# Activations of two batches turned by DMA instead of TensorE, and a half-width tile handled in pairs of chunks

## The edit

- Batches 2 and 3: x is normalised on ScalarE (scale and bias of each token), split in place, still with tokens on the partitions, into float16 parts (`x_parts`, 128 x 1024 each), and eight DMA transposes per batch, all on the SyncE queue, write `xn`. `load_x(3)` is issued behind the transposes of batch 2. The TensorE transposes of these batches and their PSUM reads are gone; `queries_keys` of these batches waits for the DMA count `turned`. TensorE now begins the queries of batch b+1 between the scores of batch b.
- GpSimd's `second_sums` waits for the transposes of both batches.
- The half-width tile: VectorE's product and rounding and ScalarE's magnitude and sign run once for two chunks on all 128 partitions. TensorE waits for ScalarE's copy and not for VectorE's product before it reuses a bank. `attn_low` of the last batch moves behind tile 2.
- VectorE's two slices of the difference of chunk 3 (`other_sum`) are cut into steps that stand among other work.
- The flag of tile 2 goes through TensorE (`low_rows`) and VectorE instead of GpSimd.

```diff
         def load_x / sync engine
+            def turn(b):
+                for t in range(TT):
+                    for part, made in enumerate((xhi_ok, xlo_ok)):
+                        sp.wait_ge(made, b * TT + t + 1)
+                        sp.dma_start(xn[:, b, part, :, t * P:(t + 1) * P], x_parts[part][:, t, :],
+                                     transpose=True).then_inc(turned, 16)
-            with sp.Fori(2, B) as b:
-                sp.wait_ge(xt_ready, b * TT)
-                load_x(b)
-            sp.wait_ge(xt_ready, B * TT)
+            sp.wait_ge(xt_ready, 2 * TT)
+            load_x(2)
+            turn(2)
+            load_x(3)
+            turn(3)
...
@@ GpSimd @@
-            pool.wait_ge(xhi_ok, 3 * TT)
-            pool.wait_ge(xlo_ok, 3 * TT)
+            pool.wait_ge(turned, 2 * TURNS)
             for k in range(HK):
                 second_sums(k)
...
@@ TensorE, batch(b), the branch of batches 1 and 2 @@
+                    pe.wait_ge(qk_lo_ok, b * 4 + 4)
+                    scores(b, range(0, 2))
+                    queries_keys(b + 1, [0])
+                    pe.wait_ge(attn_lo_ok, b * DT)
+                    scores(b, range(2, TT))
+                    pe.wait_ge(v_ok, b * TT + TT)
+                    queries_keys(b + 1, range(1, 2 * DT))
...
             for c in range(B):
                 if c >= 2:
-                    pe.wait_ge(inter_ok, c - 1)
+                    pe.wait_ge(silu_ok, c - 1)
...
@@ VectorE @@
+            def split_low(b, tiles):
+                for t in tiles:
+                    dve.wait_ge(xhi_ok, b * TT + t + 1)
+                    nc.vector.tensor_tensor(x_parts[1][:, t, :], x_at[t], x_parts[0][:, t, :],
+                                            ALU.subtract).then_inc(xlo_ok, 1)
...
+            def half_inter(i):
+                dve.wait_ge(silu_ok, 2 * i + 2)
+                nc.vector.tensor_tensor(sig0[:, i, :], sig0[:, i, :], mag[:, i, :], ALU.mult).then_inc(inter_ok, 2)
...
+            half_inter(0)
+            prob_t_low(B - 1)
+            half_quantise(0)
+            low_flags(1, 1, 1)
...
+            other_sum_first(0)
+            half_inter(1)
+            other_sum_first(1)
+            gate_0(1, 0, 1)
+            other_sum_rest(0)
+            half_quantise(1)
...
@@ ScalarE @@
+            def normalise(b, tiles):
+                for t in tiles:
+                    act.wait_ge(neg_mean_ok, b)
+                    nc.scalar.activation(x_at[t], x_at[t], ACT.Identity, bias=std[:, t:t + 1],
+                                         scale=rstd_x[:, t:t + 1]).then_inc(norm_ok, 1)
+            def split_high(b, tiles):
+                for t in tiles:
+                    act.wait_ge(norm_ok, b * TT + t + 1)
+                    if b == 3 and t == 0:
+                        act.wait_ge(turned, TURNS)
+                    nc.scalar.activation(x_parts[0][:, t, :], x_at[t], ACT.Copy).then_inc(xhi_ok, 1)
...
             def batch(b, more=True):
+                if b == 0:
+                    x_high(1, range(TT))
+                    exps(0)
+                    copy_qk(1, which=[0])
+                    std_devs(2)
+                    copy_qk(1, which=[1])
+                    normalise(2, [0, 1])
+                    split_high(2, [0, 1])
+                    copy_qk(1, which=[2])
+                    normalise(2, [2])
+                    copy_qk(1, which=[3])
+                    split_high(2, [2])
+                    prob_t_high(0)
+                    normalise(2, [3])
+                    split_high(2, [3])
```

More of the change, by code:

```diff
@@ L169, in build @@
         sums1 = tx[:, 1, :, :, :, :].rearrange("p t l k s -> p (t l k s)")
+        x_parts = [tx[:, 1, i, :, :, :].rearrange("p l k s -> p (l k s)").rearrange("p (t n) -> p t n", t=TT)
+                   for i in range(2)]
         early_half = sums1.bitcast(F32)[:, 0:GU]
@@ L294, in sum_bank @@
             return (0 if par else 2) + p
+        TURNS = 16 * 2 * TT
         T_STEPS = 16 * HK
@@ L298, in build @@
         T1_STEPS = MADE_FIRST + 22 * HK
-        T3_DVE = HK // 2
+        T3_DVE = 2
+        EARLY_FLAGS = 3
         block = ctx.enter_context(nc.Block())
@@ L564, in _ @@
                 other_sum(i, k)
-            low_parts(2, 0)
-            for n in range(3, IT + HT):
+            for n in range(EARLY_FLAGS, IT + HT):
                 reduce_max(n + QKV, 1 - n % 2)
@@ L611, in first_queries_keys, with queries_keys @@
                     mm.then_inc(qk_ready, 1)
[L613 to L617, removed]
+            def queries_keys(b, which=range(2 * DT)):
+                if b == 1:
+                    pe.wait_ge(xhi_ok, b * TT + TT)
+                    pe.wait_ge(xlo_ok, b * TT + TT)
+                else:
+                    pe.wait_ge(turned, (b - 1) * TURNS)
+                for f in which:
                     for k in range(KT):
@@ L684, in batch @@
             def batch(b, flags=False):
[L687 to L698, removed]
+                if b == 0:
+                    transposes(1, [0])
+                    pe.wait_ge(v_ok, TT)
+                    transposes(1, [1])
+                    pe.wait_ge(qk_lo_ok, 4)
+                    scores(0, range(0, 2))
+                    transposes(1, range(2, TT))
+                    pe.wait_ge(v_lo_ok, 1)
+                    scores(0, range(2, TT))
+                    queries_keys(1)
+                else:
+                    pe.wait_ge(qk_lo_ok, b * 4 + 4)
[5 more added lines that the diff above has]
+                    queries_keys(b + 1, range(1, 2 * DT))
                 transpose_probs(b)
@@ L718, in _ @@
             values(0)
-            with pe.Fori(0, B - 2) as b:
+            for b in range(B - 2):
                 batch(b)
@@ L782, in multiply @@
                         if flag is not None and k == HK - 1 and part == 0:
-                            if isinstance(flag, int) and flag == 1:
-                                pe.wait_ge(early_lo_ok, 2)
+                            if isinstance(flag, int) and flag < EARLY_FLAGS:
+                                pe.wait_ge(early_lo_ok, flag + 1)
                             else:
-                                pe.wait_ge(has_lo_ok, flag - 1)
+                                pe.wait_ge(has_lo_ok, flag - (EARLY_FLAGS - 1))
                         if between is not None and k == HK - 1 and part == 1:
@@ L808, in gate_0 @@
                 multiply(a, weights(par, 0, 0), tokens(2 * p, 0), start=True)
+                if isinstance(n, int) and n == 2 and p == 0:
+                    low_rows(2, 0, sum_bank(0, 1))
                 if not (isinstance(n, int) and p == 0):
@@ L1163, in gu_error, with statistics @@
                                                ALU.mult, ALU.subtract).then_inc(werr_ok, 1)
-            def normalise(b, first=False):
+            def statistics(b):
                 for t in range(TT):
@@ L1178, in normalise, with token_scales @@
                 ag.then_inc(mv_ok, 1)
+            def token_scales(b):
                 dve.wait_ge(std_ok, b + 1)
@@ L1183, in normalise @@
                 dve.wait_ge(rstd_x_ok, b + 1)
-                if first:
+                if b == 0:
                     nc.vector.scalar_tensor_tensor(neg_mean[:, :], mean_var[:, 2:TT, 0], -1.0, rstd_x[:, 2:TT],
                                                    ALU.mult, ALU.mult).then_inc(neg_mean_ok, 1)
+                elif b >= 2:
+                    nc.vector.scalar_tensor_tensor(std[:, :], mean_var[:, :, 0], -1.0, rstd_x[:, :],
+                                                   ALU.mult, ALU.mult).then_inc(neg_mean_ok, 1)
+            def normalise(b, first=False):
+                statistics(b)
+                token_scales(b)
                 for t in range(2 if first else TT):
@@ L1305, in _ @@
             early_half_max()
+            copy_v(0, range(TT // 2, TT))
             early_tile_max(0)
-            copy_v(0, range(TT // 2, TT))
             v_low(0)
             def batch(b, more=True):
[L1311 to L1314, removed]
+                if b == 0:
+                    x_low(1, range(0, 2))
+                    row_maxima(0, range(0, 2))
+                    x_low(1, range(2, TT))
+                    row_maxima(0, range(2, TT))
+                elif more:
+                    row_maxima(b, range(0, 2))
+                    statistics(b + 2)
+                    row_maxima(b, range(2, TT))
+                else:
+                    row_maxima(b, range(TT))
                 exponent_biases(b)
-                if isinstance(b, int) and b == 0:
+                if b == 0:
                     early_tile_max(1)
-                if not more:
+                elif more:
+                    token_scales(b + 2)
+                else:
                     gu_scales(0, 0)
                 soft_normalise(b)
+                if b == 0:
+                    statistics(b + 2)
+                    token_scales(b + 2)
                 if more:
```

(185 more changed lines are left out.)

15 lines of the change are left out of this document (3 added, 12 removed).

## What the kernel has to compute

```python
xn = _layernorm(x, axis=-1)                     # x: 4 batches x 512 tokens x 1024, float32
qkv = xn @ Wqkv + bqkv                          # 1024 -> 3 x 256
attn = softmax(q @ k.T / 16, axis=-1)           # one head of 256 per batch
a = (attn @ v) @ Wo + bo
gate, up = (xn / 128) @ w_gate.T, (xn / 128) @ w_up.T        # ternary weights, 2752 rows
inter_q = trunc(clip(silu(gate) * up * 128, -128, 127))      # whole numbers
out8 = trunc(clip((inter_q @ w_down.T) * 128, -128, 127))
result = x + a + out8
```

## Where the time went without the edit

| | before |
|---|---|
| time, median of 3 | 946.4 us (945.48 to 946.88) |
| the profiled execution, its own time | 945.15 us |
| its span in the trace | 943.4 us |
| TensorE (matmul) busy | 921.6 us, 98% |
| VectorE busy | 790.8 us, 84% |
| ScalarE busy | 580.5 us, 62% |
| GpSimd busy | 178.4 us, 19% |
| granted TensorE clock over the span | 0.991 |
| batches 0 and 1 of attention, 60 to 110 us: TensorE / VectorE / ScalarE / GpSimd busy | 49.4 / 38.2 / 21.4 / 35.5 us of 50 |
| 110 to 158 us | 47.6 / 36.9 / 19.7 / 47.3 us of 48 |
| 158 to 198 us | 40.0 / 22.6 / 21.4 / 37.2 us of 40 |
| half-width tile, 206 to 232 us | 21.7 / 22.7 / 19.0 / 24.0 us of 26 |

### One profiled run, no edit

One profiled execution on the slowest core, in us unless ns is written; L12 is line 12 of the kernel. 1 busy time (PEld: TensorE's weight loads), 2 busy tenths in 40 slices (PEclk: granted clock), 3 DMA queues, 4 the chain that ended last, 5 costly groups with the idle time before them and its releaser, 6 DMA issues.

```text
span 943.4 us, 13812 instructions
## 1 busy us (share of the span) xinstructions
PE 921.6 (98%) x4532; PEld 446.5 (47%) x4532; DVE 790.8 (84%) x1457; ACT 580.5 (62%) x852; POOL 178.4 (19%) x236
## 2 busy tenths in 40 slices
PE   7999999998999999999999999999999999999997
PEld 6566565653444444444444444444444343444443
DVE  7888596577988888888888888888888878998975
ACT  5553434646677766666666666677767555566651
POOL 0008999999000000000000000000000000000000
PEclk8999999998999999999999999999999999999999
DMA  7420200102011111111111111111123774444421
GB/s 269 164 90 1 90 0 22 46 1 90 14 66 64 65 68 67 67 67 67 67 67 67 67 67 67 67 67 67 67 87 114 321 292 157 157 156 156 156 100 45
DMA packets 18745, 87.79 MB, mean 93 GB/s; under 512 B 2320, under 2 KB 3600, under 8 KB 12688
## 3 DMA queue, kind: packets, MB, share of 16 engines
q1 hardware_dynamic: 18704, 87.24, 25.2%
HBM read 67.84 MB, written 18.35 MB: 91 GB/s over the span
## 4 chain that ended last, share of the span: by engine, by line
PE 86%; DVE 7%; DMA 3%; ACT 2%; issue 1%; SPq 0%; ACTq 0%; DVEq 0%
PE ps L789 52%; PE ps L980 12%; PE ps L941 4%; PE ps L619 2%; PE ps L623 2%; PE ps L621 2%; DMA tx<-x_feat 2%; PE ps L667 2%; PE ps L646 2%; PE ps L632 1%; PE ps L634 1%; PE ps L636 1%; PE ps L589 1%; PE ps L600 1%; PE ps L604 1%
## 5 line engine op out<-in xcount | busy, mean ns | idle before, releaser
L789 PE MATMUL ps<-xn,gu_s 128*128 128x512 f16 x672 | 158.8, 379 | 0.2 <-DVE work L1372 0.2
L789 PE MATMUL ps<-xn,gu_w 128*128 128x512 f16 x672 | 152.8, 380 | 4.7 <-DVE has_lo L1121 3.6
L789 PE MATMUL ps<-tx,gu_s 128*128 128x512 f16 x672 | 154.1, 383 | 0.1
L789 PEld LDWEIGHTS ps<-xn,gu_w 128*128 128x128 f16 x672 | 65.8, 98 | 85.1 <-DVE has_lo L1121 4.1
L789 PEld LDWEIGHTS ps<-tx,gu_s 128*128 128x128 f16 x672 | 66.2, 99 | 81.1 <-issue 2.9
L789 PEld LDWEIGHTS ps<-xn,gu_s 128*128 128x128 f16 x672 | 65.7, 98 | 79.5 <-DVE work L1372 0.7
L1360 DVE SCALAR_TENSOR_TENSOR work<-work 128x512 f16<-128x512 f32 (+1 forms) x120 | 84.7, 706 | 4.2
L789 PE MATMUL ps<-tx,gu_w 128*128 128x512 f16 x336 | 79.4, 379 | 0.7 <-DVE work L1378 0.7
L439 POOL PARTITION_ALL_REDUCE has_lo<-lo_sum x28 | 10.5, 374 | 353.7 <-ACT gu_w L1693 253.6
L1353 DVE TENSOR_SCALAR work<-work 128x512 f32<-128x512 f32 (+1 forms) x120 | 51.8, 432 | 26.7 <-ACT work L1763 26.6
L1763 ACT ACTIVATE work<-work 128x512 f32<-128x512 f32 (+1 forms) x88 | 55.0, 625 | 31.0 <-DVE work L1384 21.2
(11 more groups left out here) (225 smaller groups left out, 1763.9 us busy)
## 6 DMA issues: line engine op xcount, KB each, us to landing
gu_in<-w_gu SPq DMA_DIRECT2D x21, 1024.0 KB, 4.8
spare<-w_down SPq DMA_DIRECT2D x7, 1408.0 KB, 7.0
spill<-act_q SPq DMA_DIRECT2D x19, 512.0 KB, 2.6
xn<-spill SPq DMA_DIRECT2D x4, 2048.0 KB, 11.7
tx<-x_feat SPq DMA_DIRECT2D x8, 1024.0 KB, 5.7
gu_in<-x_tok SPq DMA_DIRECT2D x8, 512.0 KB, 3.8
gu_w<-x_tok SPq DMA_DIRECT2D x8, 512.0 KB, 6.3
out<-tx SPq DMA_DIRECT2D x16, 256.0 KB, 2.8
```

The source lines that it names most:

```text
L789: mm = nc.tensor.matmul(ps[:, bank, :], w[k], x[k][part], start=(start and k == 0 and part == 0), stop=(k == HK - 1 and part == 1), skip_g ...
```

## Measured

New time over old: 0.9917, so faster.

The changed kernel takes 938.1 us (937.67 to 938.88, 4 runs) against 945.9 us before; the ratio is 0.9917, with an interval of 0.9902 to 0.9933. That is 7.8 us faster. The forecast was 932 us, 14 us faster, in a range of 926 to 948.

What follows compares the result with a forecast made beforehand. The prediction took TensorE, busy 98% of the span, to bound the kernel almost everywhere. It summed 8.5 + 0.5 + 6 = 15 us, giving 931, then took 1 us off for the risks: 932 us, between 926 and 948.

Steps and rivals of the forecast that it cites:

- The transposes of batches 2 and 3 are worth 8.5 us, and the short waits beside them 0.5: In attention: 64 transposes taken off TensorE save 8.5 us, and the short waits that go with them about 0.5.
- The stall at the end of the half-width tile and the half clock behind it go, 6 us: At the half-width tile's end: TensorE's 4.2 us idle and about 1.8 us lost to half clock go, 6 us.
- the 7 us that I had estimated: In the half-width tile: rounding in pairs takes some 7 us of work from VectorE.
- its sums are ready 3 to 5 us before they are needed: GpSimd's sums seem ready 3 to 5 us early, while TensorE would arrive 9 to 15 us sooner; 1 us taken off.
- GpSimd ends at 236 us: GpSimd is busy without pause from the token sums to 236 us.
- A DMA transpose may take 6 us, then 960 us: Batches 2 and 3: at about 6 us per transpose TensorE waits over 20 us, about 960 us; slower had chance 0.17.
- each of eight 2.9 us between 82 and 104 us: Batch 2: tiles can be split at about 82 us, TensorE wants them at about 104; each transpose may take 2.9 us.

Runs made afterwards that it cites:

- the other parts alone: Half-width tile in pairs, VectorE's steps of chunk 3's difference and the flag of tile 2 through TensorE, put on the kernel before: 943.1 us, ratio 0.9966.
- two memsets: Changed kernel with GpSimd's more_token_sums and its slices of other_sum replaced by two GpSimd memsets: 937.2 us, ratio 0.9906 against the kernel before.

## Looking back

### Why the prediction was right in direction and 6 us too good

The main cause of the measured outcome: the change takes 64 transposes of 128 x 128 off TensorE, which is busy almost without pause, and attention ends 8.6 us sooner (the first product of the half-width tile starts at 194.2 us and not at 202.8). The kernel is 7.8 us faster, 945.9 to 938.1 us. Behind attention nothing is gained: from that product to the end it is 742.4 us and was 740.6, because there VectorE and GpSimd, and no longer TensorE, set the pace.

1. "The transposes of batches 2 and 3 are worth 8.5 us, and the short waits beside them 0.5": right to within what the traces resolve. Attention ends 8.6 us sooner, 0.5 of it from before batch 1's queries. From there on it is 8.1 us shorter with one wait of 0.7 us left, and 8.5 and 8.6 us shorter in two variants of the changed kernel that have no such wait of over 0.2 us (flag of tile 2 by GpSimd; GpSimd's later sums left out). This gain can be lost inside attention: with only the attention part of the change the kernel took 943.1 us, 2.8 below before, and in the one execution traced TensorE waited 5.8 us in batch 0 behind one VectorE subtraction of 8.7 us, so that attention ended at 200.8 us. That subtraction stands in the changed kernel too, with the same work before it, and took under 2.2 us there. That the whole change is safe from it is not shown; its four times lie between 937.7 and 938.9 us.

2. "The stall at the end of the half-width tile and the half clock behind it go, 6 us": this is the step that failed. The old stall (4.2 us idle, then 10 matmuls in 4 us at a granted clock of 0.50) did go, but a copy of it came up 12 us later: TensorE waits 0.4, 0.5, 0.9 and 3.3 us, 5.1 in all, the last for the sums behind the flag of tile 2, and has again a window with 10 matmuls at a clock of 0.50. I had counted the stall as something that the half-width tile owned. Rounding in pairs took even more off VectorE than the 7 us that I had estimated: its product and rounding rows add up to 17.5 us before and 8.9 after. But VectorE's next work came forward with TensorE, into the time in which GpSimd still ran. In the kernel before, the two slices of chunk 3's difference and the preparation of tile 2's weights ran behind GpSimd's last sum (236.4 us); in the changed kernel they ran beside it (until 245.1 us), and the slices took 9.1 us and not 6.4. VectorE even stood idle for most of 209 to 215 us, waiting for TensorE, and was full from there to the stall. The part's own size confirms it: with the new attention in both, the half-width tile, the steps and the flag are worth 0.1 us behind attention (742.5 to 742.4 us), with the old attention 3.0 (740.6 to 737.6; the kernel with these parts alone took 943.1 us). So the term is about 0 and not 6.

3. What makes VectorE late is GpSimd's work beside it. With GpSimd's later sums left out (TensorE read finished sums of another chunk, in the same number of products, and VectorE and ScalarE had the same work), the changed kernel took 929.1 us, 9.0 less, and TensorE had no wait between 60 and 345 us. The two error steps for tile 2's weights took 2.5 us and not 4.3, the off-grid steps 0.8 and not 2.1. In the kernel before, where these steps came after GpSimd's last sum, they took 2.5 and 0.8 us too. The kernel before gained 5.4 us when the same sums were left out (940.1 us), so the change is worth 11.0 us without GpSimd's work and 7.8 with it. I had seen GpSimd as a date only ("its sums are ready 3 to 5 us before they are needed"); as a date it costs TensorE 0.9 us. Date (its sums must be ready) and neighbour (it slows VectorE) together cost 9.0. The two were not timed apart, but of the 5.1 us of waits only 0.9 name GpSimd. The route of the flag matters as well: with the whole change but the flag of tile 2 left to GpSimd the kernel took 944.2 us, 6.1 more, as TensorE then waited 9.9 us for it.

4. The forecast also held that GpSimd ends at 236 us. It ends at 245.1, though it started at 74.7 us as before (74.6) and had the same sums; it is busy for 188.5 us in all and was for 178.4, so its instructions are drawn out. Its first group of sums alone lasts until 154.1 us and not 148.9. With the attention part alone it ends at 241.1 us, with the other parts alone at 238.9, so both delay it. VectorE now works from SBUF beside it where it had read PSUM, and drawn-out instructions of GpSimd lie beside these steps; that this is the reason is argued from the overlap, since no run takes VectorE's steps away. The other direction is in the traces: the new subtraction for the low part of x took from 1.25 to 2.2 us in the changed kernel, where the old one from PSUM took 1.21 to 1.23 each time.

5. "A DMA transpose may take 6 us, then 960 us": it did not happen. The forecast allowed each of eight 2.9 us between 82 and 104 us (by these two times it is 2.75). From issue to landing the median is 3.3 us, but they overlap: those of batch 2 are issued at 80.3, 81.7, 83.1 us and so on, with pauses for their tiles, the last lands at 102.0 us, and TensorE begins batch 2's queries at 104.8 without a wait.

The sum as it should have been: 8.6 us for the transposes, 0 for the stall that moved, and 1 us given back, which makes 938. In the two traces 1.8 us is given back; the kernel before had taken 945.2 us in its own, 0.8 less than its median. Of the 1.8 us, 0.7 is seen in the down product, where the wait for spilled activations grows from 0.2 to 0.9 us, and 1.1 lies before it: about 0.4 us of longer waits, and 17 matmuls where there were 19 in the second window of reduced clock behind the stall. The remainder of some tenths isn't placed.

The Trainium skill, "SBUF — State Buffer", section "SBUF: two separate sides", says that VectorE and GpSimd share one pair of SBUF ports under an exclusive lock, which a VectorE instruction takes when it runs in a two-port mode, or when it has two inputs in SBUF and the GpSimd instruction reads SBUF; whichever starts first holds the pair for its whole instruction. The runs agree in what is slowed (two SBUF inputs: 1.25 to 8.7 us; one input from PSUM: 1.21 to 1.23). They differ in how long: the subtraction of 8.7 us outlasted eight GpSimd instructions in a row, not one.

### What to carry to other kernels

A stall that an engine shows is the meeting point with a slower neighbour. Before its removal is put into a sum, follow that neighbour beyond the stall: if it is full again behind it, as VectorE was here (3.80 to 3.97 us busy in each 4 us from 236 to 252 us of the kernel before), ask what its next work will cost when it starts earlier, and beside whom. The stall may only move, and the term is then near nothing.

When work moves from PSUM to SBUF on VectorE while GpSimd is busy, price it from instructions with SBUF operands in the same stretch, in both directions. And when an experiment is to silence an engine, put nothing in the place of its work: two memsets hid a gain of 8 us here.

When a variant's time disappoints, read its trace by stage before the parts are said to depend on each other. The attention part alone had lost its gain inside attention, and its total did not say so.

### What the runs showed of the hardware that was not expected

- A VectorE subtraction with both inputs in SBUF took 8.7 us where others of its kind took 1.25 to 2.5 in five executions; it ended 1.1 us after a run of eight GpSimd instructions (80.5 to 88.6 us). Beside two GpSimd memsets four VectorE steps took 10.0 us that had taken 4.2 beside GpSimd's sums.
- With the flag of tile 2 left to GpSimd, it did nothing for 5.8 us between its last elementwise sum and a reduction over the partitions whose inputs were ready; in every trace here it did nothing for 6.8 to 7.4 us between an earlier reduction and its first sum. The change of kind may be what costs; no run here isolates it. A flag that goes through TensorE and VectorE avoids the 5.8 us, and that was worth 6.1 us.
- The times spread more with the attention part alone, 941.5 to 948.9 us, and with the flag of tile 2 left to GpSimd, 941.9 to 947.5, than in the kernel before, 945.3 to 947.3. The one subtraction that took 8.7 us suggests that chance in how VectorE and GpSimd meet is behind the first; only one execution of each was traced, so this is not shown.
